# Attention half: scores directly behind the probabilities product, whole output tiles around them, and four head placings issued by ScalarE

**Profile.** How to read it: one execution, slowest core, us unless ns; L and a number is a source line. 1 busy time by engine, 2 the same in 40 slices (tenths; PEclk the granted TensorE clock), 3 DMA queues, 4 the chain that set the end, 5 groups by cost and what they waited for, 6 DMA issues and landing times.

```text
span 1133.2 us, 24909 instructions
## 1 busy us (share of the span) xinstructions
PE 1085.6 (96%) x8096; PEld 902.0 (80%) x8096; DVE 689.6 (61%) x1119; ACT 456.1 (40%) x902; POOL 271.3 (24%) x414
## 2 busy tenths in 40 slices
PE   5999986899999999999999999999999998999998
PEld 5888876687788888788888888887888776777877
DVE  2455544666667666676765767656676675455554
ACT  4888763333333333233333333333333334233442
POOL 2212102422222222223322222322222323122220
PEclk9999988899999999999999999999999999999999
DMA  7777722223232232321323122232322326256654
GB/s 205 222 212 236 229 69 64 78 63 92 54 95 83 54 99 65 95 79 53 95 63 100 53 85 83 65 99 54 95 83 54 100 50 193 114 153 176 189 171 144
DMA packets 91340, 123.70 MB, mean 109 GB/s; under 512 B 26907, under 2 KB 44962, under 8 KB 91174
## 3 DMA queue, kind: packets, MB, share of 16 engines
q1 hardware_dynamic: 81766, 105.66, 32.5%
q10 hardware_dynamic: 9536, 17.57, 5.0%
HBM read 64.44 MB, written 25.17 MB: 79 GB/s over the span
## 4 chain that ended last, share of the span: by engine, by line
PE 74%; SPq 4%; DVE 2%; DMA 2%; issue 2%; POOL 1%; ACT 1%; DVEq 0%; POOLq 0%; ACTq 0%
PE o_ps L1198 11%; PE o_ps L1200 10%; PE o_ps L1199 10%; PE s_ps L1166 5%; PE bank L1146 5%; PE bank L1148 5%; PE bank L1147 5%; PE bank L1149 5%; PE bank L1150 5%; PE bank L1183 3%; PE s_ps L684 3%; SPq L1030 2%; PE s_ps L685 2%; PE s_ps L686 2%; PE bank L659 1%
## 5 line engine op out<-in xcount | busy, mean ns | idle before, releaser
L1401 POOL TENSOR_TENSOR rot<-rot_a,rot_b 128x512 f32<-128x512 f32 x128 | 193.1, 1519 | 581.8 <-DVE rot_b L1458 581.8
L1198 PE MATMUL o_ps<-n_hi,c_hi 128*128 128x512 f32 x512 | 210.2, 411 | 4.0 <-DVE c_lo L1498 4.0
L1200 PE MATMUL o_ps<-n_hi,c_lo 128*128 128x512 f32 x512 | 203.4, 397 | 0.0
L1199 PE MATMUL o_ps<-n_lo,c_hi 128*128 128x512 f32 x512 | 203.1, 397 | 0.0
L1498 DVE TENSOR_TENSOR c_lo<-bank,c_hi 128x1024 fp32r<-128x1024 f32 x64 | 78.3, 1224 | 151.3 <-ACT c_hi L1345 151.3
L1146 PE MATMUL bank<-q_split,w_hi 128*128 128x256 f32 x512 | 146.4, 286 | 3.0 <-PEq L69 3.0
L1148 PE MATMUL bank<-q_split,w_hi 128*128 128x256 f32 x512 | 146.1, 285 | 0.0
L1147 PE MATMUL bank<-q_split,w_lo 128*128 128x256 f32 x512 | 146.1, 285 | 0.0
L1149 PE MATMUL bank<-q_split,w 128*128 128x256 f32 x512 | 145.9, 285 | 0.0
L1150 PE MATMUL bank<-q_split,w 128*128 128x256 f32 x512 | 145.8, 285 | 0.0
L1198 PEld LDWEIGHTS o_ps<-n_hi,c_hi 128*128 128x128 f32 x512 | 96.9, 189 | 49.1 <-issue 30.6
(11 more groups left out here) (168 smaller groups left out, 1889.6 us busy)
## 6 DMA issues: line engine op xcount, KB each, us to landing
heads<-rot SPq DMA_DIRECT2D x512, 64.0 KB, 2.0
x_in<-in_x SPq DMA_DIRECT2D x16, 512.0 KB, 6.1
wo<-in_L_attn_w_o SPq DMA_DIRECT2D x8, 1024.0 KB, 5.5
x_res<-in_x SPq DMA_DIRECT2D x16, 512.0 KB, 4.2
s_x<-x_out SPq DMA_DIRECT2D x16, 512.0 KB, 3.2
out<-heads ACTq DMA_DIRECT2D x32, 256.0 KB, 3.4
rot<-s_x ACTq DMA_DIRECT2D x28, 256.0 KB, 3.2
n_lo<-s_lora_bf SPq DMA_DIRECT2D x100, 64.0 KB, 2.8
```

What stands on the lines that cost most here:

```text
L1198: pe.matmul(o_ps[:, tl, :], c_hi[:, j, toks], w["n_hi"][:, n, :], start=(n == 0), stop=False)
L1199: pe.matmul(o_ps[:, tl, :], c_hi[:, j, toks], w["n_lo"][:, n, :], start=False, stop=False)
L1200: mm = pe.matmul(o_ps[:, tl, :], c_lo[:, j, toks], w["n_hi"][:, n, :], start=False, stop=(n == 15))
L1401: nc.gpsimd.tensor_tensor(rot[:, :, g, :], rot_a[g % 2][:, :, :], rot_b[g % 2][:, :, :], ALU.add).then_inc(rope_added, 1)
```

**Starting point.**

| what | before |
|---|---|
| time, median of 3 (us) | 1133.42 (1133.32 to 1134.76) |
| profiled execution, its own time; its span (us) | 1135.3; 1133.2 |
| mean granted clock of TensorE | 0.988 |
| TensorE busy | 1085.6 us, 96% |
| VectorE, ScalarE, GpSimd busy | 61%, 40%, 24% |
| output matmuls, mean (ns), count | 397 to 411, 3 x 512 |
| heads<-rot placings: count, median from issue to landing | 512, 2.0 us |
| one half in the steady stretch, start of queries to start of queries | 24.08 us |

**Task.**

```python
# B=128 sequences of S=32 tokens, D=512, 32 heads, latent rank 64, rope 64, nope 128
x = x + attn(cond(x))                    # cond: one 32x32 mix per sequence
# attn, per head, softmax over the 32 tokens of a sequence:
scores = jnp.einsum('bhqd,bhkd->bhqk', query, key_s) * scaling
attn = jax.nn.softmax(scores, axis=-1)
out = jnp.einsum('bhqk,bhkd->bhqd', attn, v)
return out.reshape(b, s, NH * VD) @ w_o
x = x + ffn(cond2(x))                    # 4-bit weights, low-rank adapters
```

**Modification.** On TensorE, `weigh` and `scores` become neighbours. The output tile 1 of the earlier half is done whole between the queries and `weigh`, and tile 0 of the next half whole behind `scores`. Before, each was cut in an early and a late part around `weigh` and `scores`. Of the 16 placings of a half, SyncE issues 12 and ScalarE the last four. In the last chunk the groups of the feed-forward weights are spread and dequantised at other places.

```diff
@@ sync, place
-                    for h in range(4):
+                    for h in range(4 if g == 0 else 2):
...
@@ tensor
             weigh(0, 0, False)
-            output(0, 0, 0, early, True)
             scores(0, 1, False)
-            output(0, 0, 0, late, True)
+            output(0, 0, 0, every, True)
...
+            def tile_behind_queries(c, hf, first, spreads):
+
+                if spreads:
+                    spread_groups(spreads[0])
+                output(c, hf, 1, early, first)
+                if spreads:
+                    spread_groups(spreads[1])
+                output(c, hf, 1, late, first)
+
             def chunk(c, first, last=False):
                 queries(c, 0, False)
-                if last:
-                    spread_groups(0)
-                output(c - 1, 0, 1, early, first)
+                tile_behind_queries(c - 1, 0, first, (0, 1) if last else None)
                 weigh(c - 1, 1, False)
-                output(c - 1, 0, 1, late, first)
-                if last:
-                    spread_groups(1)
-                output(c - 1, 1, 0, early, first)
                 if last:
                     pe.wait_ge(half_done, 2)
                 scores(c, 0, False)
-                output(c - 1, 1, 0, late, first)
+                output(c - 1, 1, 0, every, first)
                 queries(c, 1, False)
-                if last:
-                    spread_groups(2)
-                output(c - 1, 1, 1, early, first)
+                tile_behind_queries(c - 1, 1, first, (2, 3) if last else None)
                 weigh(c, 0, False)
-                output(c - 1, 1, 1, late, first)
-                if last:
-                    spread_groups(3)
-                output(c, 0, 0, early, False)
                 if last:
                     pe.wait_ge(half_done, 4)
                 scores(c, 1, False)
-                output(c, 0, 0, late, False)
+                output(c, 0, 0, every, False)
...
@@ scalar
+            def place_last(c, hf):
+
+                act.wait_ge(rope_added, 8 * c + 4 * hf + 4)
+                for h in (2, 3):
+                    for x in range(2):
+                        row = (64 if h % 2 == 0 else 0) + HR * x
+                        act.dma_start(heads[row:row + HR, h, 2:4, :], rot[HR * h:HR * h + HR, x, 2:4, :])\
+                            .then_inc(rope_placed, 16)
+
...
                 nope(c, 0, False)
+                place_last(c, 0)
                 weighed_hi(c - 1, 1)
                 exps(c, 0)
                 nope(c, 1, False)
+                place_last(c, 1)
...
@@ vector, last chunk: dequantise(1) ahead of weighed_lo(c - 1, 1), the rows of groups 2 and 3
@@ unpacked behind shift(c, 0), dequantise(3) ahead of weighed_lo(c, 0)
```

More of the change, by code:

```diff
@@ L1361, in _ @@
             nope(0, 0, True)
+            place_last(0, 0)
             exps(0, 0)
             nope(0, 1, False)
+            place_last(0, 1)
             split_q(1)
@@ L1554, in chunk @@
                     dequantise(0)
+                    dequantise(1)
                 weighed_lo(c - 1, 1)
+                shift(c, 0)
                 if last:
-                    dequantise(1)
-                shift(c, 0)
+                    unpack_rows(2)
+                    unpack_rows(3)
                 rope(c, 1, (0,), False)
@@ L1567, in chunk @@
                 if last:
-                    unpack_rows(2)
                     dequantise(2)
+                    dequantise(3)
                 weighed_lo(c, 0)
                 residual(c - 1, 1, first)
-                if last:
-                    unpack_rows(3)
-                    dequantise(3)
                 shift(c, 1)
```

**Estimate beforehand.** TensorE, busy 96% of the span, was taken as the bound. About 0.5 us net lost in 31 halves, less start and last-half gains: 1133.4 + 15.5 - 3.5 = 1145.4 us; predicted 1145, range 1138 to 1153.

**Outcome.** Run time went up by 0.99%.

| what | before | after |
|---|---|---|
| time, median (us) | 1133.42 (1132.77 to 1134.76, 5 runs) | 1145.03 (1141.25 to 1148.12, 5 runs) |
| ratio after/before, 95% interval | | 1.0099 (1.0075 to 1.0123) |
| profiled execution, its own time; its span (us) | 1135.3; 1133.2 | 1148.12; 1146.3 |
| TensorE busy | 1085.6 us | 1084.1 us |
| one half in the steady stretch (us) | 24.08 | 24.57 |

The change made the kernel slower by 1.0%. TensorE does the same work in the same busy time, so the loss is waiting. The profiled execution of after is the slowest of its five, 3 us above their median.

The account below looks back on a forecast made before the run.

Parts of the forecast that it names:

- The step on c_lo: TensorE, next output tile: c_lo comes about 2.6 us behind the product's end, scores cover 1.86, so some 0.65 us waiting.
- The step on the saved entries: TensorE, product and scores adjacent: one pair of entry to and return from narrow products goes, saving 0.1 to 0.2 us a half.
- The step that placings hide inside the wait for c_lo: Scores: SyncE's last placing lands near 523.4, wanted at 523.1; that 0.3 us wait hides inside the wait for c_lo.
- The rival that two issuing queues contend: Placings issued by two queues: contention would take the total to 1155 us; no chance of its own given.
- The step on the start: Start of the kernel: first scores wait 8.5 us for the placings, and some 2.5 us of that go.
- The step on the last half: Last half: its waits may give another 1 us.

**Why the prediction was right.**

The prediction was 1145 us (1138 to 1153) against a measured 1145.03 us, and slower at 0.87.

**Main cause.** In the changed kernel only the scores, 1.86 us, stand between the product of probabilities and latents and the output tile that uses it. Before, 2.8 us of output matmuls of the previous tile stood there. The way from that product over ScalarE's copy c_hi and VectorE's remainder c_lo takes 2.6 us. TensorE, which bounds the kernel, therefore idles in every half (16 heads of one chunk): the output started 3.65 us behind the product's start with the scores waiting for placings (the DMAs that put the rotated part of the queries where the scores read it), and still 3.65 us when two more placings moved to ScalarE had taken that wait away, with a half at 24.57 us in both kernels and the ratio to the kernel before at 1.0051 (1141.5 us). With c_hi and c_lo made in two pieces instead, so that the output waits only for the first, a half took 24.3 us and the ratio fell from 1.0099 to 1.0015 (1137.2 us); with both edits in one kernel a half took 23.9 us and the ratio was 0.9893 (1123.8 us).

**The step on c_lo: right.** It was put at 2.6 us behind the product's end from rows of before, where the same chain ran under four pairs of the old tile. Measured: the product ended at 525.46 and the output started at 528.06, 2.60 us later. Behind scores of 1.86 us that is a wait of 0.74, where the prediction wrote 0.65.

**The step on the saved entries: right, a little low.** One change of shape less was to save 0.1 to 0.2 us a half. With c in two pieces and two more placings moved, a half takes 23.91 us in the mean against 24.08, and 23.85 where no wait is left: 0.17 to 0.23 us. Together the two steps were to cost about 0.5 us a half; it is 24.57 - 24.08 = 0.49, as the two small errors cancel.

**The step that placings hide inside the wait for c_lo: right in the steady stretch, and only just.** The forecast wait was 0.3 us; it was 0.39, and the scores started 0.46 us behind the product's end. Taking it away alone changed no half there. It is nevertheless the next bound: with c in two pieces alone, a half stops at 24.3 and not at 23.9. The placings matter far more as the changed order stands on them: with all 16 back on SyncE, the kernel took 1270 us. The rival that two issuing queues contend has nothing for it: with six placings on ScalarE and c in two pieces a half took less than before.

**The step on the start: missed.** The first scores were to come 2.5 us sooner and the total to keep that. The first product did come 2.6 us sooner, but the second came 1.8 us later than before. In between, the new order puts the scores of the second half directly behind the first product, and there their placings are waited for, which the prediction left out. SyncE issued the last of them at 201.7, and the scores started at 203.72, 6.3 us behind the product's start; before, half an output tile stood in that place, behind a wait of 2.5 us for c_lo, and the scores' own wait was 0.8 us. The profile names no releaser for this wait, but in six kernels, the one before among them, these scores start 2.0 to 2.2 us behind SyncE's last issue, about the 2.0 us that a placing needs to land. Behind the wait the granted clock was 0.50 and the scores took 3.57 us. c_hi was late there too (4.68 us behind the product, 1.21 before), behind ScalarE's four issues and the split of the next queries, but it held nothing: c_lo was ready at 204.41 and the output, behind the scores, started at 207.29. With all 16 placings back on SyncE c_hi was on time, 1.2 us behind the first product, and the second product came 35.8 us behind the first, against 31.5 in the changed kernel and 27.1 before.

**The step on the last half: right, about in size.** Its shorter waits were to give 1 us. From the 31st of 32 products to the end of attention TensorE waited 1.73 us for feed-forward weights, 1.34 for the probabilities and 1.50 for c_lo before, 4.57 in all; after, it waited 0.67 for c_lo, 2.38 for the probabilities and 0.58 for c_lo, 3.63 in all. The stretch took 35.10 us against 36.97, but part of that is work moved into the two halves ahead of it, which took 52.05 us against 50.58, of which 0.98 is the usual loss. This rests on one trace of each kernel.

**The total: luck in part.** The loss of 0.5 us was counted in 31 halves, 15.5 us. The 24 halves of the steady stretch gave 11.7. The start cost 1.8 us instead of giving 2.5; three early halves gave 0.9, as the kernel before had waited 1.2 and 1.7 us ahead of the scores in two of them; the two halves ahead of the last cost 1.5, the last gave 1.9, and the feed-forward part took 1.0 more: 13.1 us between the profiled spans, 11.6 between the medians, where the forecast was 12.0. That the total came out at the predicted number to a tenth is luck; the runs of the changed kernel alone spread over 7 us.

**What to carry to other kernels.**

Before two stages are moved together, look at what runs under them: each piece of work that is taken from between a producer and its user was also the cover of the copies between them, and here 2.8 us of cover became 1.86 for a chain of 2.6. A reorder pays only with the edits that shorten the chains it uncovers: the same order cost 12%, cost 1% and gained 1.1%, depending on who issued the placings and on how large a piece the output waited for. When DMA issues go to a compute engine, read its queue like TensorE's: what stands behind the issues starts later, and it costs where something waits for it. And follow a reorder through the first pass too: here the second scores met placings that had not landed.

**What the runs showed of the hardware.**

- **Issues on ScalarE are not free to ScalarE.** Four placings occupy its queue for 2.5 to 2.7 us, about 0.63 each, the same as on SyncE (12 in 7.54 us). With the order of before and four placings on ScalarE, c_hi behind them started 3.5 us behind its product, 1.2 without them, and the kernel took 1177.1 us for 1135.9. The Trainium skill ("DMA: Bandwidth & Descriptors", section "Issuing engines are not separate DMA queues") says that issuing from several engines saves only the sequencer's time for it, "which is usually small relative to the DMA itself". The trace agrees that this time is what is saved: SyncE's queue went from 10.06 to 7.54 us a half. It isn't small here, with 0.63 us for an issue and 2.0 us from issue to landing.
- **A wait costs twice when the clock falls.** With waits of up to 0.7 us in each half the granted clock was 1.00 over the steady stretch. With all 16 placings on SyncE and 2.9 us of waiting in each half it stood at 0.50 in the 4 us behind one such wait, and in most halves the scores then took 3.2 to 3.6 us; a half took 1.6 to 2.8 us more than the 26.8 of the wait alone, and the mean clock of the run was 0.935 for 0.988. The two levels are 1.2 and 2.4 GHz, as the Trainium skill has them ("TensorE: Matmul & The Clock Gate", section "What's actually happening"); the scores at 3.57 us for 1.86 bear out a factor of about two. With the order of before and four placings a half issued by ScalarE, halves with a wait of 1.8 us took 27.6 us three times, with the granted clock at 0.72 in the 6 us behind one of these waits, and 26.1 in most other cases.
- **Two narrow products side by side cost nothing extra.** Product and scores have different shapes (32 rows by 64 columns, 128 by 32), and in the kernel with c in two pieces and two more placings on ScalarE the scores start, in every second half, 1.05 us behind the product's start, the product's own length, and take 1.86 us as before.
